# Stage-one loads of x on ScalarE's queue, and an edge-boundary correction rewritten over 12x80

### What does this kernel compute?

```python
# x (10000, 768); src, dst (10000,), dst sorted
def gnn(h):                                   # h = layernorm(x)
    hh = h.reshape(n, 12, 64)
    ft = einsum('nhd,ed->nhe', hh, W_fc)
    a1, a2 = einsum('nhd,hd->nh', ft, attn_l), einsum('nhd,hd->nh', ft, attn_r)
    e = leaky_relu(a1[src] + a2[dst], 0.2)
    ee = exp(e - segment_max(e, dst)[dst])
    alpha = ee / segment_sum(ee, dst)[dst]
    agg = segment_sum(alpha[:, :, None] * ft[src], dst)
    return relu(einsum('nhd,ed->nhe', hh, W_res) + agg)
x = x + gnn(layernorm(x))
x = x + slot_ffn(layernorm(x))                # 64 slots: softmax dispatch, fc1, gelu, fc2, softmax combine
```

### Which lines change?

The loads of x in stage one move from SyncE's queue to ScalarE's: the first six are issued at the start of the program, and tile t+6 after the copy of tile t. The bridge keeps the 12 heads on the partitions and the 80 tiles along the row: maxima run forward and back with two scans, one matrix product sums weighted rows, and only what depends on the last rows comes late. The last rows of the last four tiles go from `zo` to `rr` directly. The first six tiles of x for the node stage are loaded ahead, and the first normalised rows, products, indices and memsets no longer wait for the scatter. Three of eight weights are loaded in the bridge (`EARLY_W`), the rest and the bias vectors in the first node tiles.

```diff
-            def load_x(st):
-                if st.after(6):
-                    sp.wait_ge(a_hh, st.t - 5)
-                sp.dma_start(xa[0:st.rows, st.slot, :], x[tile_rows(st), :]).then_inc(xa_in[st.slot], 16)
...
+            for t in range(NU):
+                sp.dma_start(xn[:, t, :], x[t * P:(t + 1) * P, :]).then_inc(n_x[t], 16)
+
+            ahead = (GROUPS - 1) * EG
+            for t in range(ET):
+                if t == ahead:
+                    for j in range(4):
+                        sp.wait_ge(e_out[j], 16 * (ahead // 4))
+                    sp.dma_start(rr[0:ahead, :], seg_rows.rearrange("(k p) r -> k p r", p=P)[0:ahead, P - 1, :])\
+                        .then_inc(b_in, 16)
+                sp.wait_ge(e_z, t + 1)
+                sp.dma_start(seg_rows[t * P:(t + 1) * P, :], zo[:, t % 4, :]).then_inc(e_out[t % 4], 16)
+                if t >= ahead:
+                    sp.dma_start(rr[t:t + 1, :], zo[P - 1:P, t % 4, :]).then_inc(b_in, 16)
...
             sp.wait_ge(b_ff, 16)
-            for load in range(RS):
+            for load in range(EARLY_W):
                 load_w(load)
...
             def nodes_io(st):
                 if st.after(NU):
                     sp.wait_ge(n_x1, st.t - 5)
-                sp.dma_start(xn[0:st.rows, st.slot, :], x[tile_rows(st), :]).then_inc(n_x[st.slot], 16)
+                    sp.dma_start(xn[0:st.rows, st.slot, :], x[tile_rows(st), :]).then_inc(n_x[st.slot], 16)
                 if st.after(3):
                     store_x1(st.shift(-3))
+                if isinstance(st.t, int) and 3 <= st.t < NU:
+                    for load in range(EARLY_W + 2 * (st.t - 3), min(RS, EARLY_W + 2 * (st.t - 2))):
+                        load_w(load)
+                    for i in range(6 * (st.t - 3), min(len(biases), 6 * (st.t - 2))):
+                        load_bias(*biases[i])
...
+            g.wait_ge(e_z, ET)
+            for i in range(3):
+                g.memset(agg[:, i, :], 0.0).then_inc(n_zero, 1)
+            g.wait_ge(b_dve, B_POS)
+            for t in range(3):
+                index(Step(t, 0, t, P))
+
+            g.wait_ge(b_dve, B_END)
+            g.sem_inc(go, 1)
+            g.indirect_dma_start(out=seg_rows[:, :], in_=ff[:, :], in_offset=None,
+                                 out_offset=bass.IndirectOffsetOnAxis(ap=first_end[:, 0:1], axis=0)).then_inc(b_fix, 16)
...
+            for t in range(3):
+                fetch(Step(t, 0, t, P))
...
-            pe.wait_ge(b_fix, 16)
+            pe.wait_ge(e_z, ET)
             x_transposes(Step(0, 0, 0, P))
             x_products(Step(0, 0, 0, P))
+            pe.wait_ge(b_in, 16 * 5)
+            pe.wait_ge(b_ff, 16)
+            pe.wait_ge(b_dve, B_POS)
+            tr(ps[0:H, M_AT:M_AT + ET], rr[:, D + H:ROW], ident[0:ET, 0:ET])
+            tr(ps[0:H, M_AT + ET:M_AT + 2 * ET], ff[:, D + H:ROW], ident[0:ET, 0:ET]).then_inc(b_pe, 1)
+            pe.wait_ge(b_act, 1)
+            pe.wait_ge(b_dve, B_DIF)
+            for i in range(2):
+                last = tr(ps[0:ET, W_AT + i * H:W_AT + (i + 1) * H], m_exp[:, i * ET:(i + 1) * ET], ident[0:H, 0:H])
+            last.then_inc(b_pe, 1)
+            pe.wait_ge(b_dve, B_ROWS)
+            mm(ps[0:ET, Z_AT:Z_AT + 512], chain[:, :], rs[:, 0:512], start=True, stop=True)
+            mm(ps[0:ET, Z_AT + 512:Z_AT + D + H], chain[:, :], rs[:, 512:D + H], start=True, stop=True).then_inc(b_pe, 1)
...
+            def load_x(st):
+                act.dma_start(xa[0:st.rows, st.slot, :], x[tile_rows(st), :]).then_inc(xa_in[st.slot], 16)
+
+            def load_ahead(st):
+
+                if isinstance(st.t, int) and st.t + NU >= FULL:
+                    return
+                act.wait_ge(a_hh, st.t + 1)
+                load_x(st.shift(NU))
...
                 copy(haT[:, b, :], bank(2 * b, D)).then_inc(a_ev, 1)
+                ahead(st)
...
+            for t in range(NU):
+                load_x(Step(t, 0, t, P))
             act.wait_ge(s_pool, POOL_SET)
...
-            act.wait_ge(b_dve, 12)
-            nc.scalar.activation(be[:, :, :], bm[:, :, :], ACT.Exp).then_inc(b_act, 1)
-            act.wait_ge(b_dve, 13)
-            nc.scalar.activation(bcf[:, :], bdf[:, :], ACT.Exp).then_inc(b_act, 1)
...
-            act.wait_ge(b_fix, 16)
+            act.wait_ge(e_sc, GROUPS)
             hh(Step(0, 0, 0, P))
+            ev1(Step(0, 0, 0, P))
             hh(Step(1, 0, 1, P))
-            ev1(Step(0, 0, 0, P))
+            act.wait_ge(b_dve, B_DIF)
+            nc.scalar.activation(m_exp[:, :], m_dif[:, :], ACT.Exp).then_inc(b_act, 1)
...
+            mT, fT = ps[0:H, M_AT:M_AT + ET], ps[0:H, M_AT + ET:M_AT + 2 * ET]
+            dve.wait_ge(b_pe, 3)
+            link(v.tensor_tensor(m_in[:, 0:ET - 1], fT[:, 1:ET], rc[:, 1, 0:ET - 1], ALU.add))
+            link(v.tensor_tensor(m_all[:, :], mT, m_in[:, :], ALU.max))
+            link(v.tensor_tensor_scan(m_fwd[:, :], rc[:, 0, 0:ET], m_all[:, :], -BIG, ALU.add, ALU.max))
+            link(v.tensor_tensor_scan(m_seg[:, ::-1], rc[:, 0, ET:0:-1], m_fwd[:, ::-1], -BIG, ALU.add, ALU.max))
+            link(v.tensor_tensor(m_end[:, 1:ET], m_seg[:, 0:ET - 1], rc[:, 1, 0:ET - 1], ALU.add))
+            v.tensor_tensor(m_dif[:, 0:ET], mT, m_seg[:, :], ALU.subtract)
+            link(v.tensor_tensor(m_end[:, :], fT, m_end[:, :], ALU.max))
+            link(v.tensor_tensor(m_dif[:, ET:2 * ET], fT, m_end[:, :], ALU.subtract))
...
+            link(v.tensor_tensor(wl, ps[0:ET, W_AT:W_AT + H], rr[:, D:D + H], ALU.mult))
+            link(v.tensor_tensor(by_head(rs), by_head(rr), wl.unsqueeze(2).broadcast_to([ET, H, DH]), ALU.mult))
+            link(v.tensor_tensor(fl, ps[0:ET, W_AT + H:W_AT + 2 * H], fl, ALU.mult))
+            link(v.tensor_tensor(by_head(ff), by_head(ff), fl.unsqueeze(2).broadcast_to([ET, H, DH]), ALU.mult))
+            dve.wait_ge(b_pe, 5)
+            link(v.scalar_tensor_tensor(btot[:, :], ps[0:ET, Z_AT + D:Z_AT + D + H], 1.0e-30, fl, ALU.max, ALU.add))
+            link(v.reciprocal(btot[:, :], btot[:, :]))
+            link(v.tensor_tensor(ff[:, 0:D], ps[0:ET, Z_AT:Z_AT + D], ff[:, 0:D], ALU.add))
+            link(v.tensor_tensor(by_head(ff), by_head(ff), btot[:, :].unsqueeze(2).broadcast_to([ET, H, DH]), ALU.mult))
```

More of the change, by code:

```diff
@@ L96, in build @@
     WQ = 3 * D
+    EARLY_W = 3
     XO = 3 * RS
@@ L155, in build @@
         need = sb("need", [P, ET], I32)
+        rc = sb("rc", [H, 2, ET + 1])
         yw = sb("yw", [P, 2, G, C, GR])
@@ L184, in build @@
         sel_last = scratch("sel_last", [P, ET])
+        lastr = scratch("lastr", [H, ET])
         dst_ti = scratch("dst_ti", [P, ET], I32)
@@ L229, in build @@
         ff = scratch("ff", [ET, ROW])
[L230 to L236, removed]
+        rs = scratch("rs", [ET, D + H])
+        m_in = scratch("m_in", [H, ET])
+        m_all = scratch("m_all", [H, ET])
+        m_fwd = scratch("m_fwd", [H, ET])
+        m_seg = scratch("m_seg", [H, ET])
+        m_end = scratch("m_end", [H, ET])
+        m_dif = scratch("m_dif", [H, 2 * ET])
+        m_exp = scratch("m_exp", [H, 2 * ET])
         btot = scratch("btot", [ET, H])
-        bz = scratch("bz", [ET, D])
         ph.close()
@@ L345, in build @@
         CW = 8
+        B_POS, B_DIF, B_ROWS, B_END = 6, 16, 18, 24
         F_HZ, F_SUM, F_OUT = 10, 15, 21
@@ L362, in build @@
         LOGITS = (5, 2)
+        M_AT, W_AT, Z_AT = 7 * 512 + 336, 7 * 512, 5 * 512
         QL = FULL // NG
@@ L432, in store_row @@
                 sp.dma_start(node_rows[tile_rows(st), :], frow[0:st.rows, st.slot, :]).then_inc(a_st[st.slot], 16)
[L434 to L440, removed]
+            for t in range(NU):
+                store_row(Step(t, 0, t, P))
+            with sp.Fori(1, FULL // NU) as lap:
+                for k in range(NU):
+                    store_row(Step(lap * NU + k, lap, k, P))
+            store_row(Step(FULL, FULL // NU, 0, TAIL))
             sp.wait_ge(a_tab, NT)
@@ L466, in _, with load_bias @@
             sp.wait_ge(b_ff, 16)
-            for load in range(RS):
+            for load in range(EARLY_W):
                 load_w(load)
[L469 to L477, removed]
+            biases = [(buf, vec, j, j * GR + twin * QUADS) for j in range(G) for twin in range(2)
+                      for buf, vec in ((b1_sb, b1), (b2_sb, b2))]
+            def load_bias(buf, vec, j, at):
+                sp.dma_start(buf[at:at + QUADS, :], vec.rearrange("(i j) f -> j i f", j=G)[j]).then_inc(f_in, 16)
             def store_x1(st):
@@ L528, in _ @@
             g.memset(wres[:, :], 0.0).then_inc(s_edge_pad, 1)
+            g.memset(rc[:, :, :], 0.0).then_inc(s_edge_pad, 1)
             g.memset(ident[:, :], 0.0).then_inc(s_ident, 1)
@@ L594, in _, with index, fetch @@
                                  in_offset=bass.IndirectOffsetOnAxis(ap=first_end[:, 0:1], axis=0)).then_inc(b_ff, 16)
[L595 to L613, removed]
+            def index(st):
```

(95 more changed lines are left out.)

### Where does the old version spend its time?

The page is one execution under the profiler, slowest core; times in us unless marked ns, Lnnn a source line. Parts: engine busy times, 40 slices in busy tenths (PEclk is TensorE's granted clock), DMA queues, the critical chain, the costliest instruction groups (busy, mean ns, idle before and its releaser), DMA issues.

```text
span 1131.7 us, 25001 instructions
## 1 busy us (share of the span) xinstructions
PE 927.7 (82%) x7795; PEld 739.6 (65%) x7795; DVE 839.8 (74%) x1693; ACT 572.1 (51%) x1125; POOL 448.8 (40%) x593
## 2 busy tenths in 40 slices
PE   1878888968799996389999999999999766577777
PEld 0877788855456563278888888888888554344444
DVE  4777788826588875279999999999999676375455
ACT  1666777734255553057667666676666321122111
POOL 1055622158688830155455444554445331000000
PEclk9999999969799998599999999999999888989888
DMA  3799999877999985976666565655554479999999
GB/s 134 229 310 312 309 324 330 296 246 230 331 365 363 371 312 216 342 239 207 221 197 197 190 199 186 196 189 183 184 185 159 170 283 398 396 360 414 414 414 379
DMA packets 121697, 310.60 MB, mean 274 GB/s; under 512 B 25836, under 2 KB 27272, under 8 KB 121642
## 3 DMA queue, kind: packets, MB, share of 16 engines
q1 hardware_dynamic: 87946, 236.09, 57.6%
q0 software_dynamic: 15488, 51.24, 14.8%
q10 hardware_dynamic: 18208, 22.57, 5.5%
HBM read 197.56 MB, written 127.09 MB: 287 GB/s over the span
## 4 chain that ended last, share of the span: by engine, by line
DVE 35%; PE 23%; issue 17%; DMA 14%; ACT 3%; POOL 3%; ACTq 2%; DVEq 2%; SPq 1%; POOLq 0%
DVE gat L1516 7%; DVE x L1519 7%; DMA xa<-x 6%; PE ps L991 4%; DMA out<-xo 4%; PE ps L794 3%; DVE bnn L1521 3%; DVE uu L1533 2%; DVE bnn L1522 2%; PE ps L974 2%; PE ps L734 2%; POOL xg L582 2%; PE ps L959 2%; PE ps L724 2%; DVE vv L1384 2%
## 5 line engine op out<-in xcount | busy, mean ns | idle before, releaser
L582 POOL DMA_INDIRECT xg<-node_rows,src_i x80 | 127.6, 1595 | 39.6 <-issue 26.6
L562 POOL DMA_INDIRECT tga<-node_table,dst_i x80 | 85.2, 1065 | 141.2 <-DMA node_table<-table 101.1
L899 PE MATMUL ps<-wres,hnT 128*128 128x128 f32 x948 | 120.6, 278 | 2.0 <-ACT hnT L1011 1.8
L724 PE MATMUL ps<-wfc,haT 128*128 128x132 f32 x948 | 120.6, 277 | 0.4 <-ACT table L1011 0.4
L1626 DVE TENSOR_TENSOR xo<-ps,xo 128x768 f32<-128x768 f32 x79 | 75.4, 957 | 58.2 <-PE ps L991 50.8
L615 POOL DMA_INDIRECT agg<-seg_rows,ixn x80 | 87.5, 1094 | 70.7 <-POOL ixn L612 64.8
L899 PEld LDWEIGHTS ps<-wres,hnT 128*128 128x128 f32 x948 | 113.3, 194 | 3.4 <-ACT hnT L1011 2.4
L862 PE MATMUL ps<-slT,uT 128*128 128x64 f32 x948 | 114.8, 271 | 0.9 <-ACT uT L1011 0.9
L724 PEld LDWEIGHTS ps<-wfc,haT 128*128 128x128 f32 x948 | 113.5, 191 | 0.6 <-issue 0.6
L862 PEld LDWEIGHTS ps<-slT,uT 128*128 128x128 f32 x948 | 112.1, 192 | 1.2 <-ACT uT L1011 1.1
L794 PE MATMUL ps<-vv,same 128*128 128x512 f32 x160 | 92.2, 659 | 13.3 <-DVE vv L1384 13.3
(11 more groups left out here) (246 smaller groups left out, 2025.6 us busy)
## 6 DMA issues: line engine op xcount, KB each, us to landing
wr<-w SPq DMA_DIRECT2D x32, 1152.0 KB, 13.9
seg_rows<-zo SPq DMA_DIRECT2D x80, 396.0 KB, 5.7
node_rows<-frow SPq DMA_DIRECT2D x78, 396.0 KB, 3.7
xn<-x SPq DMA_DIRECT2D x79, 384.0 KB, 3.4
xa<-x SPq DMA_DIRECT2D x78, 384.0 KB, 4.5
x_dram<-x SPq DMA_DIRECT2D x78, 384.0 KB, 2.6
out<-xo SPq DMA_DIRECT2D x78, 384.0 KB, 11.7
xo<-x_dram ACTq DMA_DIRECT2D x54, 384.0 KB, 13.2
```

The lines of the kernel that those rows point to most:

```text
L562: g.indirect_dma_start(out=tga[:, k, :], out_offset=None, in_=node_table[:, :], in_offset=bass.IndirectOffsetOnAxis(ap=dst_i[:, k:k + 1], ...
L582: g.indirect_dma_start(out=xg[:, t % XR, :], out_offset=None, in_=node_rows[:, :], in_offset=bass.IndirectOffsetOnAxis(ap=src_i[:, t:t + 1 ...
L724: last = mm(bank(4 + 2 * b + c // 3, FC, c % 3 * FC), haT[:, b, c * P:(c + 1) * P], wfc[:, c, :], start=True, stop=True)
L899: last = mm(bank(3, P, c * P), hnT[:, c * P:(c + 1) * P], wres[:, :], start=True, stop=True)
```

### How fast was the old version?

| | before |
|---|---|
| median of three runs | 1131.65 us |
| profiled execution, its time and its span | 1133.47 us, 1131.7 us |
| PE, DVE, ACT, POOL busy | 82%, 74%, 51%, 40% |
| stage one, 180 to 220 us: PE, DVE, ACT busy of 40 us | 35.70, 33.57, 29.55 us |
| the same: granted TensorE clock, DMA share, GB/s | 1.00, 0.98, 329 |
| bridge, 440 to 490 us: PE, DVE, ACT busy of 50 us | 19.54, 14.86, 5.89 us |
| the same: granted TensorE clock, DMA share, GB/s | 0.56, 0.84, 289 |
| x tile, from issue to landing, median | 4.5 us |
| one VectorE operation in the bridge over 80x768 | 0.95 us |

### What was expected?

The prediction saw time lost to VectorE's idling for x in stage one and to the bridge, where everything waits in line. It summed 1131.65 - 9 - 21 + 6, about 1108 us, range 1094 to 1123.

### Did it help?

Change in run time: -2.6%.

The kernel takes 1102.66 us (median of four runs, 1099.58 to 1103.13) against 1131.08 us before in the same comparison: a ratio of 0.9743, with a 95% interval of 0.9721 to 0.9765, so 28.4 us less.

What follows compares the result with a forecast made beforehand.

Steps and rivals of the forecast that it cites:

- 9 us from the loads: Stage one: asking for x earlier from ScalarE's queue gains 9 us of VectorE's 23.6 us idle.
- 21 us from the bridge: Bridge: a shorter chain and faster scatter bring the node stage's first sum from 486.38 to near 465, 21 us gained.
- 6 us given back by the node stage: Node stage: five weights and sixteen vectors, 19 us of issue within about 13, delay the seventh tile's load; 6 us charged.
- 79 issues at 0.40 us: Stage one: issuing the loads takes ScalarE 32 us in all, on an engine about 74% busy, eating into the gain.
- The DMA engines are nearly full, with a share of 0.98: Stage one: DMA engines already at 0.98 between 180 and 220 us, which eats into the loads' gain.
- The estimate for its chain: Bridge: the new chain of operations takes 10.5 us instead of 22.3, so the scatter leaves near 457.5.
- the 3 to 4 us for the scatter to land: Bridge: with three weights ahead instead of eight, the scatter lands in 3 to 4 us instead of 7.4.
- ScalarE as the limit of stage one at 2.75 us a tile: Slower case, stage one: issues make ScalarE the limit, +18 us; kernel near 1140 us; slower by over 0.3% given 0.05.
- first inputs delayed by the early loads: Same slower case: early loads delay the first inputs so far that the bridge's gain is lost; kernel near 1140 us.

### Why was the prediction right, and where its terms were not?

The forecast was 1108 us, within 1094 to 1123; the kernel took 1102.66. The direction and the two places were right. That the sum came out so near is in part luck: forecast were 9 us from the loads, 21 us from the bridge and 6 us given back by the node stage; the shifts between the two traces are 25.1, 15.5 (20.4 less 4.8, rounded) and 13.0 us. So the loads brought 16 us more than was counted, the bridge 5.5 less, and the node stage took 7 more; these errors largely cancelled. The edge stage between them added 2.2 us, for which the forecast had no term; the cause of these stays open.

**The main cause: the loads of x are requested earlier.** Before, SyncE's queue held load and store in turn, and each load stood behind a store that waited for a step of a later moment: at the median it was issued 5.86 us after its buffer had come free and 4.76 us before its tile was used, where a load took 4.5 us to land. VectorE idled 34 times, 23.6 us in all, for x; from the first tile to the last it took 199.1 us. After, a load was issued 1.12 us after its buffer came free and 7.87 us before its use, 3.1 us earlier as the forecast had said (about 3); VectorE idles not once for x, and the tiles take 174.9 us. With this part alone the kernel took 1105.43 us, 25.9 less than before. What counts is the moment and not the queue: with the loads in ScalarE's queue, but issued as late as before, VectorE idled 24.6 us again and the kernel took 1133.47 us. With loads and stores all left in SyncE's queue, but the stores three tiles later in it, no engine waited for x; the kernel took 1124.62 us, and 1107.65 us once ScalarE also no longer waited for a small store to land. The second and the third of these times (1133.47 and 1124.62) are of one execution each.

The Trainium skill, in the page "DMA: Bandwidth & Descriptors", section "Issuing engines are not separate DMA queues", says that transfers started by different engines run on the same 16 DMA engines, so that spreading them only saves issue time. The runs agree: the second queue at the old moment gave nothing (200.7 us for stage one), and one queue at the new moment, with ScalarE's wait for the small store put off, gave all (174.3 us).

**Forecast: 9 of the 23.6 us, since 79 issues at 0.40 us would burden ScalarE. This is the term that was mis-sized.** The 0.40 us came from an issue that stood behind a wait for a copy to end, and ScalarE stood idle around it for 0.77 us. The new issues ran beside the copy ahead of them. ScalarE's timeline, first the old issue and what followed it, then before and after, with the copy of a tile, the issue (after only), and the next copy:

```profile
188.81 0.40 ACTq L1018 DMA_DIRECT2D node_table<-table  x1
189.32 0.29 ACT L1035 ACTIVATE mva<-mva,kc 128x1 f32<-128x1 f32 x1 [0.77 <-ACT table L1011]
```

```profile
184.74 0.81 ACT L1011 ACTIVATE haT<-ps 128x768 f32<-128x768 f32 x1 [0.55 <-PE ps L734]
185.45 0.83 ACT L1011 ACTIVATE frow<-ps 128x792 f32<-128x792 f32 x1
```

```profile
102.72 0.81 ACT L1026 ACTIVATE haT<-ps 128x768 f32<-128x768 f32 x1 [0.38 <-PE ps L750]
102.88 0.34 ACTq L1048 DMA_DIRECT2D xa<-x  x1
103.43 0.83 ACT L1026 ACTIVATE frow<-ps 128x792 f32<-128x792 f32 x1
```

The second copy starts 0.71 us after the first in both, and in none of the 77 such pairs of either trace later than that: the issues cost ScalarE nothing that shows. Even at 0.40 us each they would not have made it the limit: 29.55 of 40 us busy are 1.9 us a tile, and with the issue 2.3, below the 2.55 that a tile took.

**Forecast: the DMA engines are nearly full, with a share of 0.98, and leave little.** Wrong as well. The share rose to 1.02, the rate from 321 to 363 GB/s between 140 and 180 us. With the loads asked for earlier, the same engines moved 13% more. TensorE is now the engine with the least idle time, 38.4 of 40 us busy; that it is the limit was not tried.

**Forecast: the bridge brings the first sum 21 us nearer.** Right in size from the gather on, and 5.5 us short in all: from the gather of the first rows to the first sum it took 22.55 us instead of 42.91. The estimate for its chain held: from the issue of the first weights, which follows the landing of the first rows, to the scatter it took 11.05 us (435.53 - 424.48; the estimate was 10.5) instead of 22.29. So did the 3 to 4 us for the scatter to land: the next gather is issued 3.90 us after it. Not foreseen was that the gather itself starts 12.7 us after the last scaled row instead of 7.9. SyncE now waits for the store of edge tile 75 to land before it issues that of tile 76, and puts a single-row copy behind each of the last four stores; the last store was issued at 414.70 us, 1.8 us after ScalarE had finished its rows at 412.93, where before it was issued as they were finished. The larger part is that this store then took 5.5 us to land instead of 2.3, beside the copy of the other 76 last rows issued at 410.36. Both are read from the traces; neither was tried by itself, and why the landing took longer stays open.

**Forecast: 6 us given back by the weights and vectors queued between tiles 3 and 5 of the node stage.** Right in kind, but half the measured size: from the first to the seventh sum it took 40.9 us, before 27.9, so 13.0 us. The forecast had counted the time of issue in SyncE's queue, 19 us; the transfers held the queue for 16.9 us (446.00 to 462.91). What was left out is that the delayed load then had to land beside the weights just issued, with DMA shares above 1.00: the load, issued at 463.31 us, was ready only at 474.37, some 11 us later, where the median over the whole kernel is 3.4. TensorE stood still from 470 to 475 us, and worked at half clock (0.50 granted, 1.2 GHz) for 5 us more. With these transfers spread over tiles 6 to 35 the kernel took 1088.62 us, 14.0 us less. Without the loads' part, the bridge's part was worth only 5.4 us (1125.91 us).

**Feared: ScalarE as the limit of stage one at 2.75 us a tile, and first inputs delayed by the early loads.** Neither came: the first statistics ran at 23.0 us instead of 23.9, and stage one ran at 2.24 us a tile (174.9 us over 78 steps) instead of 2.55 (the forecast's 2.52 divides the same 199.1 us by 79). The 2.75 us does not come out of the forecast's own rows, which give 2.3 as said above.

### What carries over to other kernels?

Look in the trace at what stands ahead of a load in its queue: a load that needs only a free buffer loses its lead behind a store that waits for a later step, and reordering the one queue was worth nearly as much as a second queue here, once a wait on another engine that the new order exposed was put off too (1107.65 us against 1105.43). A DMA share near one does not prove a limit while an engine still waits for single loads; compare the rate with the best stretch of the same kernel. And when a prologue's transfers are moved out of a bridge, place them one at a time where the DMA share has room: put in a burst ahead of a load that the next tiles need, they took back 13.0 of the 15.5 us that the bridge had gained, and with them spread over 30 tiles the kernel took 14.0 us less.

### What did the runs show of the hardware?

An issue on ScalarE's queue (0.34 us) ran within the 0.81 us of the copy before it and moved the next copy by nothing; around an issue of 0.40 us behind a wait for a copy to end, ScalarE did stand idle, 0.77 us before the next operation.

At DMA shares of 0.92 to 0.97 the engines moved 315 to 321 GB/s in stage one, and at 1.02 to 1.03 they moved 363 to 369 GB/s with the same shapes of transfers, whether all of them in SyncE's queue or the loads in ScalarE's.

With all loads and stores of stage one in one deep queue, ScalarE waited four times, 10.4 us in all, for a 48 KB store issued three tiles earlier on its own queue; with the loads in ScalarE's queue it did not wait for it. The cause stays open.
